# Value products of the last attention in five groups, with eight places for turned probabilities

### What does this kernel compute?

```python
# layer 0, per batch item, 128 rows of width 160
n = layer_norm(x);  x = x + attention(n, n)          # 20 heads of 64
n = layer_norm(x);  x = x + attention(n, context)    # keys and values from the 256-wide context
x = geglu_ff(layer_norm(x)) + x
# layer 1: 20 heads of 8; context rows 0..76 are "text", 77..127 are "ip",
# and each of the two segments has its own weights and its own softmax
q = split_heads(x @ Wq.T)
out = attend(q, k_text, v_text) + attend(q, k_ip, v_ip)
x = merge_heads(out) @ Wo.T + bo + x
```

### Which lines change?

The value products of a window are issued at rounds that a table names: windows 0 to 4 in round 5, 5 to 9 in round 7, 10 to 14 in round 10, 15 to 17 in round 11, and 18 and 19 in round 12, each time behind the scores and ahead of the transposes. Before, they came two by two in rounds 3 to 12 behind all other work of the round, except that windows 4 and 14 stood ahead of the transposes. The places for turned probabilities grow from four to eight, with room from buffers that are free by then; ScalarE's wait for the value products goes eight windows back in place of four. The products themselves and the work of the other engines stay.

```diff
-SPLIT_ROUNDS = tuple(r for r in range(ROUNDS) if (2 * r + 1) % Q1 == 0)
+
+VALUES_AT = {5: (0, 5), 7: (5, 10), 10: (10, 15), 11: (15, 18), 12: (18, 20)}
+PLACES_T = 8
...
-        pT_pairs = [[pT[:, 0, :], pT[:, 1, :]], [oT[:, :], v_flat[:, odd_at:odd_at + T]]]
+        pT_at = [pT[:, 0, :], pT[:, 1, :], oT[:, :], v_flat[:, odd_at:odd_at + T]]
+        pT_at += [t[:, 0, :] for t in (qT, kT)] + [staging[:, 0:T], staging[:, T:2 * T]]
...
-                    if r >= 2:
-                        act.wait_ge(av1_full, w - 3)
-                    nc.scalar.activation(pT_pairs[r % 2][i], pT1[i][:, :], ACT.Copy).then_inc(t1_done, 1)
+                    if w >= PLACES_T:
+                        act.wait_ge(av1_full, w - PLACES_T + 1)
+                    nc.scalar.activation(pT_at[w % PLACES_T], pT1[i][:, :], ACT.Copy).then_inc(t1_done, 1)
...
-                       pT_pairs[w // 2 % 2][w % 2][:, h * N:(h + 1) * N], g == 0, first == GROUP_W - 1)
+                       pT_at[w % PLACES_T][:, h * N:(h + 1) * N], g == 0, first == GROUP_W - 1)
...
-                if r - LAG1_V in SPLIT_ROUNDS:
-                    window_values(2 * (r - LAG1_V))
+                for w in range(*VALUES_AT.get(r, (0, 0))):
+                    window_values(w)
                 if 0 <= r - LAG1_T < ROUNDS:
                     window_transposes(r - LAG1_T)
...
-                if 0 <= r - LAG1_V < ROUNDS:
-                    for i in range(r - LAG1_V in SPLIT_ROUNDS, 2):
-                        window_values(2 * (r - LAG1_V) + i)
```

More of the change, by code:

```diff
@@ L1131, in window_values @@
                     mm(o1[32 * h:32 * h + 32, k * N:(k + 1) * N], vx[b % 2][:, z:z + 32],
-                       pT_pairs[w // 2 % 2][w % 2][:, h * N:(h + 1) * N], g == 0, first == GROUP_W - 1)
+                       pT_at[w % PLACES_T][:, h * N:(h + 1) * N], g == 0, first == GROUP_W - 1)
                 for h in range(QH):
                     last = mm(sums1[32 * h:32 * h + 32, :], sum_cols[:, g * 32:g * 32 + 32],
-                              pT_pairs[w // 2 % 2][w % 2][:, h * N:(h + 1) * N], False, g == Q1 - 1)
+                              pT_at[w % PLACES_T][:, h * N:(h + 1) * N], False, g == Q1 - 1)
                 last.then_inc(av1_full, 1)
```

### Where does the old version spend its time?

The page is one execution under the profiler, slowest core; times in us unless marked ns, Lnnn a source line. Parts: engine busy times, 40 slices in busy tenths (PEclk is TensorE's granted clock), DMA queues, the critical chain, the costliest instruction groups (busy, mean ns, idle before and its releaser), DMA issues.

```text
span 233.6 us, 5415 instructions; the slowest of 8 cores (230.4 to 233.6 us)
## 1 busy us (share of the span) xinstructions
PE 224.0 (96%) x1990; PEld 191.9 (82%) x1990; DVE 139.0 (60%) x299; ACT 145.4 (62%) x485; POOL 133.8 (57%) x150
## 2 busy tenths in 40 slices
PE   3999999999999999999999999999999999899995
PEld 2877898888999887787888989887878997678894
DVE  3876665665647558256536365554573249988913
ACT  2497596785969423678838456392463448897760
POOL 2486789259797854036944906052824999942220
PEclk9998889999999999999999999999999999999999
DMA  2899989503826004000010000000000000000000
GB/s 68 169 240 271 218 221 246 164 4 94 204 62 143 3 0 126 3 1 0 7 39 3 0 3 0 3 1 0 20 0 1 3 0 0 3 0 3 17 20 28
DMA packets 11004, 13.94 MB, mean 60 GB/s; under 512 B 993, under 2 KB 7778, under 8 KB 10978
## 3 DMA queue, kind: packets, MB, share of 16 engines
q1 hardware_dynamic: 10832, 13.53, 22.8%
q10 hardware_dynamic: 146, 0.07, 0.1%
HBM read 13.27 MB, written 0.33 MB: 58 GB/s over the span
## 4 chain that ended last, share of the span: by engine, by line
PE 83%; DVE 5%; POOL 5%; ACT 3%; DMA 2%; issue 1%; ACTq 0%; POOLq 0%; DVEq 0%
PE pAB L737 23%; PE pS L737 15%; PE pY L737 13%; PE pO L737 11%; PE pT_ L737 7%; PE pO L867 4%; PE pT_ L867 3%; PE pT_ L1119 2%; DMA ident<-in_ident 2%; PE pY L1119 1%; POOL q_rest L375 1%; POOL prob L402 1%; POOL q_lo L375 1%; PE pS L973 1%; ACT prob L548 1%
## 5 line engine op out<-in xcount | busy, mean ns | idle before, releaser
L402 POOL TENSOR_TENSOR prob<-prob,rden 128x512 f32<-128x512 f32 x40 | 41.0, 1041 | 50.1 <-DVE rden L1295 49.7
L548 ACT ACTIVATE prob<-pAB,nmx 128x128 f32<-128x128 f32 x80 | 28.1, 376 | 5.8 <-DVE nmx L1287 5.8
L548 ACT ACTIVATE prob<-pS,nmx 128x128 f32<-128x128 f32 x80 | 28.4, 421 | 0.0
L548 ACT ACTIVATION_READ_ACCUMULATOR prob<-pS,nmx 128x1 f32 x80 | 21.0, 263 | 0.0
L1287 DVE TENSOR_REDUCE nmx<-pAB 128x4 f32<-128x512 f32 x20 | 12.9, 686 | 10.0 <-PE pAB L737 10.0
L548 ACT ACTIVATION_READ_ACCUMULATOR prob<-pAB,nmx 128x1 f32 x80 | 17.3, 216 | 0.0
L539 ACT ACTIVATE pT<-pO 128x512 f32<-128x512 f32 x10 | 6.0, 603 | 14.7 <-PE pO L867 14.7
L1282 DVE COPY kT<-pAB 128x512 f32<-128x512 f32 x10 | 6.9, 692 | 12.9 <-PE pAB L737 12.9
L698 ACT ACTIVATE prob<-prob 128x1024 f32<-128x1024 f32 x10 | 10.6, 1061 | 5.7 <-DVE prob L1448 5.7
L1282 DVE COPY kT<-pS 128x512 f32<-128x512 f32 x9 | 6.2, 691 | 13.2 <-PE pS L737 13.2
L539 ACT ACTIVATE vz<-pO 128x512 f32<-128x512 f32 x10 | 6.0, 598 | 12.2 <-PE pO L867 12.2
(11 more groups left out here) (303 smaller groups left out, 689.4 us busy)
## 6 DMA issues: line engine op xcount, KB each, us to landing
staging<-in_k SPq DMA_DIRECT2D x5, 320.0 KB, 4.2
staging<-in_v SPq DMA_DIRECT2D x4, 320.0 KB, 4.5
staging<-in_q SPq DMA_DIRECT2D x3, 320.0 KB, 7.1
strA<-in_wo SPq DMA_DIRECT2D x1, 800.0 KB, 10.1
strB<-in_wo SPq DMA_DIRECT2D x1, 800.0 KB, 8.5
staging<-in_q_rest SPq DMA_DIRECT2D x3, 240.0 KB, 6.5
row<-in_rows SPq DMA_DIRECT2D x1, 640.0 KB, 11.1
staging<-in_w SPq DMA_DIRECT2D x2, 320.0 KB, 3.3
```

The lines of the kernel that those rows point to most:

```text
L402: pool.tensor_tensor(v, v, rden[:, u % 2, hh, :].unsqueeze(2).broadcast_to([P, B, N]), ALU.mult).then_inc(norm_done, 1)
L548: last = nc.scalar.activation(prob[:, u % 2, hh, b * N:(b + 1) * N], duo[u % 2][hh][:, b * N:(b + 1) * N], ACT.Exp, bias=nmx[:, u % 2, hh, ...
```

### What were the times without the change?

| | |
|---|---|
| time, median of 3 | 234.06 us (233.78 to 234.23) |
| profiled execution, span | 233.6 us (cores 230.4 to 233.6 us) |
| TensorE busy | 224.0 us (96%), 1990 products |
| VectorE busy | 139.0 us (60%) |
| ScalarE busy | 145.4 us (62%) |
| GpSimd busy | 133.8 us (57%) |
| chain that ended last, TensorE's share | 83% |

### What was predicted before the run?

TensorE was taken to bound the last stage, VectorE almost level. Scores at 214.9, 4.0 us to the second reciprocal's end and 9.0 us of work gave 227.9 against 228.0, no change: 234.0 us, range 233.4 to 234.7.

### What happened to the run time?

Change in run time: +0.58%.

The changed kernel takes 235.93 us (median of 6, five of them between 235.15 and 235.99); the kernel before, in the same runs, takes 234.2 us. The ratio is 1.0058, with a 95% interval of 1.0042 to 1.0075: about 1.4 us slower, and between 1.0 and 1.8 us by the interval. The profiled execution took 235.9 us, and its slowest core is core 2.

What follows compares the result with a forecast made beforehand.

Steps and rivals of the forecast that it cites:

- Groups cost time, and five fewer save about 1.0 us of TensorE's work: Last stage, TensorE: 0.2 us for each group of value products; ten groups become five, about 1.0 us of 27 less.
- The eight places only allow the lag and shorten nothing: Places for turned probabilities, last stage: eight of them let value products come later, with no time gained by themselves.
- TensorE runs empty for about 1.1 us ahead of the second spreading: Rounds 8 and 9: TensorE has only scores and transposes, windows 10 and 11 having moved behind, and idles about 1.1 us.
- The scores of round 8 start 0.56 us earlier, and the second reciprocal with them: Scores at about 214.9 against 215.46: 0.8 us saved, 0.25 us taken back; then 4.0 us to the second reciprocal's end.
- Behind the second spreading stand 9.0 us of work: TensorE from the second spreading to the end of the value products: spreadings, windows, transposes and output product, 9.0 us together.
- The end behind the last value products stays as it is: Last stage behind the last value products: the forecast gave no term for it and took its length as unchanged.
- The strongest way to the slower side: Five-window bursts hold transposes VectorE's shifts wait for, some 0.5 us more each; kernel 234.9 us; chance of slower 0.25.

### Why was the prediction wrong: TensorE's saving was made, and then waited away twice?

The change makes the kernel 0.58% slower (interval 0.42 to 0.75%), about 1.4 us, where no change was predicted: 234.0 us, in a range up to 234.7, against 235.93 us measured. The step that failed first is that the second item's reciprocal would come 0.56 us earlier: it came no earlier. The main cause of the loss is the order of TensorE's work in rounds 8 and 9 of the last stage. Windows 10 and 11 were moved behind the spreading of the second item's inverted sums, so TensorE has no value products there and stands idle for 1.18 us until ScalarE and VectorE deliver. Putting these two windows back ahead of that spreading, in round 9, and nothing else, shortened the last stage by 0.85 us, from 31.82 to 30.97 us.

Step by step:

- **Groups cost time, and five fewer save about 1.0 us of TensorE's work: right.** From the wait on the query split to the last reciprocal its busy time fell from 26.82 to 25.71 us. The clean price is ahead of the scores of round 8, where four groups fewer took it from 14.22 to 13.34 us, about 0.2 us each; over the whole way a kernel with six groups had less busy time, 25.66 us, than this one with five. The value products use 32 columns of weights and the products around them 128, and one window's group takes 0.57 us where each further window adds 0.44 us. The Trainium skill states in "TensorEngine Tiling (Array Packing)", Key Properties, that changing the tiling mode drains the engine. The trace agrees with that, but no run here separates such a drain from other costs of entering a group.
- **The eight places only allow the lag and shorten nothing: right.** With the eight places and the old order the last stage took 30.58 to 30.60 us, as before.
- **TensorE runs empty for about 1.1 us ahead of the second spreading: right in place and size.** It was 1.18 us, of which 0.92 us ended with ScalarE's copy of turned probabilities and 0.26 us with the second reciprocal.
- **The scores of round 8 start 0.56 us earlier, and the second reciprocal with them: this step failed first.** It took 0.8 us saved by four groups less one wait of 0.25 us. The traces show 0.27 us of waiting for a shift in round 5, which the sum had not, and 0.47 us for the first reciprocal in place of 0.25. Counted from the last split of queries, the scores of round 8 start at 14.61 us after and 14.76 before, only 0.15 us earlier. VectorE does not use even that. It starts the maxima of round 8 at 15.53 us after and 15.54 us before, since it first waits 1.31 us for the transposes behind the five-window group and then has a shift and an addition to do. The second reciprocal starts at 17.93 against 17.94 us. Of the 0.88 us that TensorE saved in its groups up to there 0.73 us went into its own waits, and the rest into VectorE's.
- **Behind the second spreading stand 9.0 us of work: too small.** From the start of that spreading (218.77 us) to the last reciprocal (228.09 us) it took 9.32 us. The terms took a spreading as 0.67 us and the last group of two windows as 1.01 us. Before a group of value products the spreading takes 0.86 us the first and 0.77 us the second time, start to start (0.87 and 0.76 us in the kernel before), and the last group until the reciprocal 1.15 us. Counted from the same split the spreading started at 18.92 us where the forecast comes to 18.28, 0.64 us later, and this way was 0.32 us longer; together they turn the forecast of a last reciprocal 0.1 us earlier into one 0.86 us later.
- **The end behind the last value products stays as it is: taken for granted, and wrong by 0.39 us.** The third item's output product needs the third spreading, a ScalarE copy and a GpSimd multiplication of 1.0 us before it. The kernel before laid four windows of value products (1.93 us) over this way; the changed one only two, because it issues windows 16 and 17 ahead of the third spreading. So TensorE waits 0.64 us for GpSimd, and the last spreading, which needs nothing from that product, stands behind it. With windows 16 and 17 moved back into the last group, the wait was gone and the stage was 0.4 us shorter, 31.42 us. The last spreading started at 229.58 us, 0.5 us after its own operand was done, right behind the product issued ahead of it. The Trainium skill has it in "PSUM — Partial Sum Buffer", Engine vs sequencer instructions, that matrix products start and complete in program order, and the trace agrees.
- **The strongest way to the slower side was named as the five-window bursts that hold the transposes: the hold is real, the price was not.** With the group of round 7 issued behind the transposes, VectorE's 1.31 us wait for them was gone, but the stage shortened by only 0.1 us, to 31.72 us. TensorE's idle time moved to the spreading, 1.16 us, because VectorE then had to wait for the output product and the scores instead. And with windows 10 and 11 back in round 9 the last reciprocal came 0.86 us earlier while VectorE's 1.31 us wait was still there. What an order would bring that holds neither the transposes nor the scores was not tried.

With both repairs of the order, windows 10 and 11 in round 9 and windows 16 and 17 in the last group, the stage took 30.58 us, the time of before; whole times, about 254.7 us for both kernels there, gave a ratio to before of 1.0009 (0.9992 to 1.0026). Those two causes are the loss. Why even this kernel, with six groups in place of ten, is not faster is only partly settled. From window 10 on its groups are those of the kernel before, so its four saved groups all lie ahead of the scores of round 8. Its second reciprocal starts at 17.91 us against 17.94 before, so the saving ahead of it is waited away as well, and 0.27 and 0.46 us of that are TensorE's waits for the shift in round 5 and for the first reciprocal; an order without these two, or a lighter load on VectorE, was not tried.

### What carries over to other kernels?

Work of the busiest engine that waits for nobody is also what covers the ways of the other engines. Before it is gathered into fewer groups, write down for every result that comes back (here the inverted sums, the copies, GpSimd's product) how long its way is and what the busy engine has left to do meanwhile; a setup cost saved where that engine then waits is not saved. When one engine is nearly always busy and another's way through a round is about as long, compare where fixed events start, counted from a common event, before summing durations. Where the engine takes its work in order, put a product whose operand is still on its way behind one whose operand is there.

### What did the runs show of the hardware that I had not expected?

The last stage repeats to 0.03 us across the eight cores of each kernel, and, in the order of before, across two executions with four and with eight places (30.57 to 30.60 us), while whole spans within one execution of the changed kernel differ by 2.3 us (231.7 to 234.0 us). A stretch between two fixed instructions showed differences of 0.1 us for which whole times were too coarse. And a group of value products that was put into idle time showed no price: the sixth group in round 9 was expected to cost 0.2 us and brought the last reciprocal back to 27.37 us, where ten groups have it at 27.38.
